# Channel products: units that run through the channels back and forth and share an operand

**Trace summary.** One profiled execution on the slowest core, in us unless ns is written; L12 is line 12 of the kernel. 1 busy time (PEld: TensorE's weight loads), 2 busy tenths in 40 slices (PEclk: granted clock), 3 DMA queues, 4 the chain that ended last, 5 costly groups with the idle time before them and its releaser, 6 DMA issues. The chain is left out here.

```text
span 914.8 us, 16209 instructions
## 1 busy us (share of the span) xinstructions
PE 701.5 (77%) x4371; PEld 504.1 (55%) x4374; DVE 670.7 (73%) x1651; ACT 514.0 (56%) x955; POOL 526.6 (58%) x356
## 2 busy tenths in 40 slices
PE   1777777777777728776878878888776688999995
PEld 0433333333333418666767766777654553788884
DVE  3687878777787720168889888888999984577774
ACT  2456565555656526654667676766645452566663
POOL 2389989899899840056776676667778860000000
PEclk9999999999999978998999999999988899999998
DMA  5157887878788997889999998999698878878843
GB/s 148 46 158 214 229 230 219 236 208 231 208 229 252 315 328 301 354 325 350 328 385 330 365 383 309 363 365 357 211 322 313 295 253 320 340 288 307 307 157 140
DMA packets 187773, 251.97 MB, mean 275 GB/s; under 512 B 7116, under 2 KB 138444, under 8 KB 179788
## 3 DMA queue, kind: packets, MB, share of 16 engines
q1 hardware_dynamic: 186828, 250.70, 81.4%
q10 hardware_dynamic: 896, 0.69, 0.3%
HBM read 150.70 MB, written 100.66 MB: 275 GB/s over the span
## 5 line engine op out<-in xcount | busy, mean ns | idle before, releaser
L614 PE MATMUL psum<-w_proj,rows_turned 64*128 64x320 f32 x1024 | 188.2, 471 | 44.1 <-DVE x L488 13.3
L614 PEld LDWEIGHTS psum<-w_proj,rows_turned 64*128 64x128 f32 x1024 | 84.9, 187 | 125.9 <-DVE x L488 32.5
L564 ACT ACTIVATE two_gates<-psum 128x384 f32<-128x384 f32 x176 | 83.2, 493 | 87.4 <-PE psum L614 87.0
L1058 PE MATMUL psum<-wide 128*128 128x128 f32 x896 | 108.4, 281 | 24.7 <-ACT wide L1148 24.7
L1058 PEld LDWEIGHTS psum<-wide 128*128 128x128 f32 x896 | 105.8, 197 | 25.8 <-issue 25.6
L893 PE MATMUL psum<-squares,v_t 128*128 128x128 f32 x560 | 113.5, 316 | 2.4 <-DVE squares L965 1.0
L1370 POOL TENSOR_TENSOR centred<-big,small 128x512 f32<-128x512 f32 x64 | 65.3, 1042 | 78.3 <-DVE small L1274 78.3
L1359 POOL TENSOR_TENSOR x_centred<-x,small 128x1024 f32<-128x1024 f32 x32 | 60.8, 1901 | 84.5 <-DVE small L1256 84.5
L1100 PE MATMUL psum<-w_out,turned 128*128 128x128 f32 x512 | 75.8, 309 | 43.7 <-ACT turned L1168 43.7
L913 ACT ACTIVATE squares<-psum 128x128 f32<-128x128 f32 x280 | 77.5, 277 | 55.3 <-PE psum L893 44.7
L1100 PEld LDWEIGHTS psum<-w_out,turned 128*128 128x128 f32 x512 | 69.8, 218 | 67.7 <-ACT turned L1168 67.4
(11 more groups left out here) (147 smaller groups left out, 1536.6 us busy)
## 6 DMA issues: line engine op xcount, KB each, us to landing
x_in<-in_x SPq DMA_DIRECT2D x64, 512.0 KB, 6.3
pair<-ab_scratch SPq DMA_DIRECT2D x28, 1024.0 KB, 8.7
wide<-ab_scratch SPq DMA_DIRECT2D x28, 1024.0 KB, 10.7
x_in<-g_scratch SPq DMA_DIRECT2D x32, 512.0 KB, 6.5
x_scratch<-x SPq DMA_DIRECT2D x32, 512.0 KB, 7.0
wx_scratch<-wide SPq DMA_DIRECT2D x30, 512.0 KB, 10.2
g_scratch<-two_gates SPq DMA_DIRECT2D x22, 512.0 KB, 6.8
ab_scratch<-x SPq DMA_DIRECT2D x11, 1024.0 KB, 6.2
```

The lines of the kernel that those rows point to most:

```text
L564: act.activation(gates[u % 3][:, r, :].rearrange("p (t g) -> p t g", t=2), psum[:].rearrange("p a b -> p (a b)")[:, bank * 512:(bank + 2) ...
L614: last = pe.matmul(psum[:, bank + par, 0:PROJ], rows_turned[rows, u % 2, r, :], w_proj[rows, weight_places[par]], start=True, stop=True)
L1058: last = pe.matmul(psum[:, q, c * P:(c + 1) * P], a_rows[:, q, 2 * c + par, :], b_ring[s][:, 4 * q + c, par], start=par == 0, stop=par == 1)
```

**Timings so far.**

- time, median of 3 runs: 918.51 us (917.1 to 919.05)
- the profiled execution's own time: 916.72 us
- its span: 914.8 us
- DVE (VectorE) busy: 670.7 us, 73% of the span
- PE (TensorE) busy: 701.5 us, 77%
- DMA queue q1: 250.70 MB, 81.4% of 16 engines

**Task.**

```python
def _L0_conv_ref(pair_representation, pair_mask, ...):
    z = layer_norm(pair_representation, ln_pair_g, ln_pair_b)
    A = jax.nn.sigmoid(z @ gate1_w + gate1_b) * (z @ linear1_w + linear1_b)
    B = jax.nn.sigmoid(z @ gate2_w + gate2_b) * (z @ linear2_w + linear2_b)
    m = pair_mask[..., None]
    A = A * m
    B = B * m
    G = jax.nn.sigmoid(z @ gate_w + gate_b)
    vals = jnp.einsum('bikc,bjkc->bijc', A, B)
    out = G * (layer_norm(vals, ln_out_g, ln_out_b) @ out_w + out_b)
    return out * m

def _L0_ffn_ref(x, W, V, gamma, beta):
    Wx = jnp.einsum('bti,hi->bth', x, W)
    flat = Wx.reshape(B * T, H)
    mean = jnp.mean(flat, axis=0)
    var = jnp.var(flat, axis=0)
    Wx = ((flat - mean) * jax.lax.rsqrt(var + BN_EPS) * gamma + beta).reshape(B, T, H)
    def step(yt, wx_t):
        yt = jax.nn.sigmoid(wx_t + yt @ V.T)
        return (yt, yt)
    _, ys = jax.lax.scan(step, y0, jnp.swapaxes(Wx, 0, 1))
    return jnp.swapaxes(ys, 0, 1)

x = x + _L0_conv_ref(_ln_c(x), ...)
x = x + _L0_ffn_ref(_ln_t(x), ...)       # on the tokens, reshaped
```

**Modification.** Each unit runs through the eight channel groups in the reverse order of the unit ahead of it, and the order of the units is such that two neighbouring units share either their half of A or their half of B. So the operand that the last groups of a unit left in its slots is used again by the first groups of the next unit: four B loads fall away at the first unit change, two A loads at the second and two B loads at the third. The signals of A and B are separate now, and the blocks of tokens are taken in the order in which the units make them. The loop over the middle steps that make products is written out for all engines, since the slots and channels no longer repeat every two steps.

```diff
--- before.py
+++ after.py
@@ -357,7 +357,8 @@
         UM = 2
         NCG = C // CG
         AHEAD_AB = 3
-        ab_ld = [sem(f"ab_loaded_{s}") for s in range(UM)]
+        a_ld = [sem(f"a_loaded_{s}") for s in range(UM)]
+        b_ld = [sem(f"b_loaded_{s}") for s in range(UM)]
 
         FIRST = 4
         first_ld = [sem(f"first_ab_loaded_{s}") for s in range(FIRST)]
@@ -365,23 +366,70 @@
         ab_slots = [(pair[:, 0:2048], wide[:, 0:2048]), (pair[:, 2048:4096], wide[:, 2048:4096]),
                     (later[0], later[1]), (later[2], later[3])]
 
-        def load_ab(sp, n, s, signal, which=(0, 1)):
-
-            unit, cg = n // NCG, n % NCG
-            if 0 in which:
-                sp.dma_start(ab_slots[s][0], ab_d[:, bass.ds(cg, 1), bass.ds((unit // 2 % 2) * NJ, NJ), :].rearrange(
+        def unit_of(n):
+
+            return n // NCG
+
+        def channels(n):
+
+            return n % NCG if unit_of(n) % 2 == 0 else NCG - 1 - n % NCG
+
+        def a_half(unit):
+            return (unit + 1) // 2 % 2
+
+        def b_half(unit):
+            return unit // 2
+
+        def a_slot(n):
+
+            return n % FIRST if n < NCG else n % 2 if n < 2 * NCG else 1 - n % 2
+
+        def b_slot(n):
+
+            if n < NCG:
+                return n % FIRST
+            if n < NCG + FIRST:
+                return (2 * NCG - 1 - n) % FIRST
+            return 1 - n % 2 if n < 3 * NCG else n % 2
+
+        def a_is_there(n):
+            return n in (2 * NCG, 2 * NCG + 1)
+
+        def b_is_there(n):
+            return NCG <= n < NCG + FIRST or n in (3 * NCG, 3 * NCG + 1)
+
+        def a_loaded(n):
+
+            if n < NCG:
+                return first_ld[n % FIRST], 32 * (n // FIRST) + 32
+            return a_ld[a_slot(n)], 16 * len([m for m in range(NCG, n + 1) if a_slot(m) == a_slot(n) and not a_is_there(m)])
+
+        def b_loaded(n):
+
+            if n < NCG:
+                return first_ld[n % FIRST], 32 * (n // FIRST) + 32
+            if n < NCG + FIRST:
+                return first_ld[b_slot(n)], 64
+            return b_ld[b_slot(n)], 16 * len([m for m in range(NCG, n + 1) if b_slot(m) == b_slot(n) and not b_is_there(m)])
+
+        def load_a(sp, n, signal):
+            unit, cg = unit_of(n), channels(n)
+            sp.dma_start(ab_slots[a_slot(n)][0], ab_d[:, cg:cg + 1, a_half(unit) * NJ:(a_half(unit) + 1) * NJ, :].rearrange(
                 "p o i f -> p (o i f)")).then_inc(signal, 16)
-            if 1 in which:
-                sp.dma_start(ab_slots[s][1].rearrange("p (h f) -> p h f", h=2),
-                         ab_d[:, bass.ds(CG + cg, 1), :, :].rearrange("p o (h q b) f -> p (o h) q (b f)", h=2, q=2)[
-                             :, :, bass.ds(unit % 2, 1), :].rearrange("p h o f -> p h (o f)")).then_inc(signal, 16)
+
+        def load_b(sp, n, signal):
+            unit, cg = unit_of(n), channels(n)
+            q = b_half(unit)
+            sp.dma_start(ab_slots[b_slot(n)][1].rearrange("p (h f) -> p h f", h=2),
+                         ab_d[:, CG + cg:CG + cg + 1, :, :].rearrange("p o (h q b) f -> p (o h) q (b f)", h=2, q=2)[
+                             :, :, q:q + 1, :].rearrange("p h o f -> p h (o f)")).then_inc(signal, 16)
 
         def load_group_ahead(n, part):
 
             def load(sp):
                 for u in range(UP):
                     sp.wait_ge(ab_st[u], 16 * len(range(u, 3 * NB // 4, UP)))
-                load_ab(sp, n, n, first_ld[n], (part,))
+                (load_a, load_b)[part](sp, n, first_ld[n])
             return load
 
         LOAD_STEP = 30
@@ -701,13 +749,21 @@
             return dram[bass.ds(half * HALF, HALF), :, :].rearrange("i (h b j) c -> i h b (j c)", h=2, b=NJ)[
                 :, :, bass.ds(jb, 1), :].rearrange("i h o f -> i h (o f)")
 
+        def image_half(e):
+
+            return (e + NCG) // NJ % 2
+
+        def token_rows(e):
+
+            return e % NCG + NCG * (e // NJ)
+
         def wx_place(e, u):
 
-            return slot["W", e % NJ][:, BLK:2 * BLK] if isinstance(e, int) and e >= NB - 2 else wx_sb[:, u, :]
+            return slot["W", token_rows(e)][:, 0:BLK] if isinstance(e, int) and e >= NB - 2 else wx_sb[:, u, :]
 
         def token_block(dram, e):
 
-            return dram[bass.ds(e % NJ, 1), :, bass.ds(e // NJ % 2, 1), :].rearrange("b p g f -> p (b g f)")
+            return dram[bass.ds(token_rows(e), 1), :, bass.ds(image_half(e), 1), :].rearrange("b p g f -> p (b g f)")
 
         def vals_block(e):
 
@@ -720,11 +776,9 @@
             for it in range(HEAD):
                 for u in range(UM):
                     body(it, u, True)
-            with eng.Fori(HEAD, inner - 1) as it:
+            for it in range(HEAD, inner):
                 for u in range(UM):
                     body(it, u, True)
-            for u in range(UM):
-                body(inner - 1, u, True)
             if last_unit_unrolled:
                 for it in range(inner, NB // UM):
                     for u in range(UM):
@@ -978,18 +1032,22 @@
                 for n in range(AHEAD_AB, NCG):
 
                     after(sp, quad_done, 2 * (n - FIRST) + 2)
-                    load_ab(sp, n, n % FIRST, first_ld[n % FIRST])
+                    load_a(sp, n, first_ld[n % FIRST])
+                    load_b(sp, n, first_ld[n % FIRST])
 
                 sp.wait_ge(quad_done, 2 * (NCG - FIRST) + 2)
-                load_ab(sp, NCG, 0, ab_ld[0])
+                load_a(sp, NCG, a_ld[a_slot(NCG)])
 
                 def body(it0, u0, products):
                     t = UM * it0 + u0
-                    if products and (not isinstance(it0, int) or t + NCG + 1 < NB):
-
-                        sp.wait_ge(quad_done, 2 * (t + NCG - 1) + 2)
-                        sp.sem_inc(taken, 1)
-                        load_ab(sp, t + NCG + 1, (u0 + 1) % UM, ab_ld[(u0 + 1) % UM])
+                    if products and t + NCG + 1 < NB:
+                        n = t + NCG + 1
+
+                        sp.wait_ge(quad_done, 2 * (n - 2) + 2)
+                        if not a_is_there(n):
+                            load_a(sp, n, a_ld[a_slot(n)])
+                        if not b_is_there(n):
+                            load_b(sp, n, b_ld[b_slot(n)])
                     it, u = lag(it0, u0, 7, UM)
                     if exists(it, u, UM, NB):
                         e = UM * it + u
@@ -1003,9 +1061,9 @@
                         after(sp, x2_ready, e - 1)
                         sp.sem_inc(taken, 1)
                         sp.dma_start(x_in[:, u, :].rearrange("p (h f) -> p h f", h=2),
-                                     block_tokens(x[0], e // NJ % 2, e % NJ)).then_inc(x_ld2[u], 16)
+                                     block_tokens(x[0], image_half(e), token_rows(e))).then_inc(x_ld2[u], 16)
                         sp.dma_start(x_in[:, 2 + u, :].rearrange("p (h f) -> p h f", h=2),
-                                     block_tokens(g_d, e // NJ % 2, e % NJ)).then_inc(x_ld2[u], 16)
+                                     block_tokens(g_d, image_half(e), token_rows(e))).then_inc(x_ld2[u], 16)
                     it, u = lag(it0, u0, 2, UM)
                     if exists(it, u, UM, NB):
                         e = UM * it + u
@@ -1032,7 +1090,7 @@
                             sp.wait_ge(v_turn, NB)
                         what = TAIL_LOADS[t - NB - 1]
                         if what in RESIDENT:
-                            sp.dma_start(slot[what][:, 0:BLK], wx_d[what[1], :, 0, :]).then_inc(main_sig.loaded[what], 16)
+                            sp.dma_start(slot[what][:, BLK:2 * BLK], wx_d[what[1], :, 1, :]).then_inc(main_sig.loaded[what], 16)
                         else:
                             load_block(sp, main_sig, what)
                 over_steps(sp, body, True)
@@ -1116,7 +1174,8 @@
                                 pe.wait_ge(quad_out, 2 * NB)
                             hold_clock(pe, 1, 4)
                     if more:
-                        products(UM * it0 + u0 + NCG, u0, ab_ld[u0], 32 * it0 + 32)
+                        n = UM * it0 + u0 + NCG
+                        products(n, b_slot(n), *b_loaded(n))
                 over_steps(pe, body)
                 open_accumulators(pe)
                 normalise_products(pe)
@@ -1134,7 +1193,7 @@
 
                     slot = vals[:, bass.ds((n // NCG) % 2, 1), :, :].rearrange("p o j c -> p (o j) c")
                     act.wait_ge(quad_done, 2 * n + q + 1)
-                    act.activation(slot[:, :, bass.ds((n % NCG) * CG + 4 * q, 4)],
+                    act.activation(slot[:, :, channels(n) * CG + 4 * q:channels(n) * CG + 4 * q + 4],
                                    psum[:, q, :].rearrange("p (c j) -> p j c", c=4), ACT.Copy).then_inc(quad_out, 1)
                 def keep_wx(e, u, q):
 
@@ -1158,7 +1217,8 @@
 
                 def body(it0, u0, more):
                     if more:
```

(10 more changed lines are left out.)

**After the run.** Change in run time: -2.6%.

| | before | after |
|---|---|---|
| time, median | 917.81 us (916.5 to 919.05, 4 runs) | 891.56 us (888.34 to 894.14, 4 runs) |
| ratio after to before | | 0.9735, 95% interval 0.9702 to 0.9767 |
| span of the profiled execution | 914.8 us | 890.9 us |
| queue q1 | 250.70 MB | 242.31 MB |

The kernel became 2.65% faster, 26 us, against the 7 us that were forecast.

The account below looks back on a forecast made before the run. Transfers were taken to bound the steps, with VectorE close behind. Gains of 4.4 us (later unit changes), 2 us (first) and 0.6 us (straight code) made 7 us: 918.5 to 911.5 us, 903 to 918 us 8 times in 10.

Parts of the forecast that it names:

- argued from the bytes: Eight operand loads of 1.05 MB out of 48 removed: 2.9 us each, 23 us in all, if transfers alone set the time.
- The forecast of 7 us: Whole kernel: gains of 4.4, 2 and 0.6 us summed to 7 us, from 918.5 to 911.5 us; faster 0.8.
- the four steps that are a load lighter at the later unit changes: Lightened steps at the later unit changes: 1.1 us gain each, 4.4 us together.
- transfers bound the steps: Steps from about 400 to 680 us: 4.2 MB at 0.354 gives 11.8 us a step, VectorE close behind at about 10.1.
- ScalarE's wait: ScalarE's waits for an operand load: 23.0 us over 14 waits, about 1 us for each of 24 steps.
- a step can't fall below about 10.5 us: A lightened step falls only to what the engines need, about 10.5 us, so the loads' slack isn't banked.
- The four steps at the first unit change: Lightened steps where the pipeline is filling, VectorE busy only 9.9 us of 40, transfers 95% busy: 2 us gain together.
- Straight code: Steps written out instead of looped: some loop ends fall away, 0.6 us gain.
- The slow side: Code fetched through full DMA engines, 0.4 us for each of 16 steps, loads' gain lost to other waits: 924 us; slower 0.09.

**Why the prediction was right in direction and wrong in size.**

**The main cause.** The kernel became faster because ScalarE no longer waits for operand B ahead of an eviction (its copy of a transposed block out of PSUM) that TensorE needs. In the kernel before one semaphore told of both loads, and ScalarE waited for both at the top of each step, though it copies only A; B landed 10.8 us after its issue, A 8.8. Behind that wait in ScalarE's order stood the eviction of the turned block, behind that the output product on TensorE, and behind that the gate on VectorE, an instruction that stands once in each of the 32 steps. Over as many steps VectorE's waits fell from 31.0 to 10.9 us with the change, and those of the gate for the output product from 10.3 to 0.7 us. The change gave A and B signals of their own, in order to load them separately, and ScalarE's wait for B went away with that. With the signals alone split in the kernel before, all loads kept, the time was 0.9758 of it (interval 0.9715 to 0.9802); the whole change gave 0.9735 (0.9702 to 0.9767). With ScalarE's wait for B put back into the changed kernel the time was 0.9943 (0.9921 to 0.9965), and with nothing but that wait and the copy it heads moved behind the eviction in the kernel before, 0.9753 (0.9722 to 0.9784), though ScalarE still waited 17.6 us for B there, of 23.0.

**That it would be faster was right, for a reason that carries little of the gain.** The prediction argued from the bytes. With the eight loads put back into the changed kernel the time was 0.9757 (0.9723 to 0.9791), which can't be told from the 0.9735 with them left out. Only while the wait for B stood did the rest of the change show: 0.9943, some 5 us of 914.23. The forecast of 7 us was near that part; which of the loads, the order and the straight code brought it was not tried one by one, save that straight code alone gave 1.0004. The traces point to the loads: the four steps that are a load lighter at the later unit changes, given 1.1 us each, took 10.2, 13.2, 12.1 and 11.2 us in the kernel before and 10.1, 10.1, 10.0 and 10.1 us with the wait put back, from one trace each. So the forecast priced what the loads save in a kernel that keeps the wait, and this change took the wait away.

**That transfers bound the steps was the step that failed.** The prediction divided a step's 4.2 MB by the 354 GB/s that the DMA engines were moving at 92 to 98% busy, and took 11.8 us as the step's cost (the quotient is 11.9; the steps with products took 11.5). But 354 GB/s was what the kernel asked for at that pace, not what the engines could do. The kernel before itself moved 374 GB/s from 360 to 400 us at 95% busy, and 400 to 427 GB/s in eleven of the 40 slices of 4 us whose mean was 353. With the signals split and all loads kept they moved 395 GB/s, and the whole change showed 409 GB/s over 40 us:

```profile
480.00:520.00 40.00, 35.92 (x257) 29.51 (x256) 37.13 (x83) 32.00 (x40) 31.14 (x28) 1.00 1.03 409
```

A high busy share of DMA engines left room for a tenth more bytes in a second. The Trainium skill, in Perfetto Trace Analysis, section Identifying the Most-Contended Engine, calls the occupancy of 16 DMA engines misleading, and the trace agrees: the share went from between 0.92 and 0.98 only to 1.03, the rate from between 336 and 361 GB/s up to 409 GB/s. The same page of the Trainium skill, section Roofline, lets a core that is alone on its memory take more than its share of 358 GB/s, up to about 435 GB/s; 409 GB/s here is above the one and below the other. DMA: Bandwidth & Descriptors of the Trainium skill, section Where 436 GB/s comes from, has the memory side bind at about 358 GB/s for such transfers; the measured 409 GB/s differs, and the measurement decides.

**ScalarE's wait was read as the size of a price that is paid only in part.** The prediction took its 23.0 us over 14 waits as about 1 us for each step, and let only four later steps have it back, since only those had a load less. It never asked which instruction that waited needed which load: the line was a copy of `pair` (A) into rows, and the wait ended on the load of `wide` from the scratch tensor (B). The row of the wait and the code of its line together say that the wait is for something that the instruction doesn't read, and the diff split the very signal. A second row of the same view, 385 to 645 us, was passed over, TensorE's wait for the eviction behind it, which is the larger:

```profile
PE psum L1100 <- ACT turned L1168: 43.3, 22, 4.5
```

In the steps from 420 to 616 us it fell from 34.7 us to 17.6 with the change, and to 6.0 with only ScalarE's order changed. Before, then after:

```profile
PE psum L1100 <- ACT turned L1168: 34.7, 17, 4.5
```

```profile
PE psum L1158 <- ACT turned L1228: 17.6, 19, 2.7
```

**That a step can't fall below about 10.5 us was nearly right.** The mean step was 11.04 us before and 10.27 after, measured from gate to gate over 31 steps, and it stayed at 10.4 with only the signals split and all loads kept; single steps with products came down to 10.0 us. VectorE is then busy 37 us of 40. This is why the eight loads are worth nothing more once the wait is gone: the steps are then near VectorE's pace either way. What was wrong is which steps come near that floor: most of the 24 with products (10.36 us in the mean, 11.53 before), not four.

**The four steps at the first unit change** were given 2 us together, as the place of a filling pipeline. The first gate came 0.7 us earlier, as it did with only the signals split, and the second 8.5 us behind it in both kernels; that is all they brought. The step behind them was the one to fall: from the second gate to the third it went from 13.4 us to 9.6. Its B is loaded in both kernels, and ScalarE had waited 3.7 us for it. It was the wait again: with only the signals split and every load kept it took 9.6 us too, and with the wait put back and the loads left out 14.0 us.

**Straight code** was given 0.6 us of gain and, as the strongest way to the other side, 0.4 us a step of loss, neither of them from a trace. Alone in the kernel before it measured 1.0004 (0.9984 to 1.0024); neither shows. The slow side counted 16 steps in the loop; the code has 14, and 16 times 0.4 us would have made 924.9 us, not 924.

**What to carry to other kernels.**

Where a wait in the trace is ended by a load that the waiting instruction doesn't read, split the semaphore, or move the instruction behind those that others wait for: here one late operand, waited for at the head of ScalarE's step, held up three engines. Ask of each wait what stands behind it in its engine's order, not how long it is: with 23.0 us of waits for B ahead of the eviction this kernel took 917.8 us, with 17.6 us of them behind it 894.4 us. And take the rate of a "full" DMA for its limit only when the same bytes can't be moved faster with the other waits gone.

**What the runs showed of the hardware.**

TensorE's clock adds to such a wait. In the long step of the kernel before that is shown above, the engine had stood idle for 3.17 us when its 16 output products began, and the granted clock of that stretch was a mix of the two levels, 1.2 and 2.4 GHz (PE's busy time, clock, DMA share, GB/s):

```profile
505.00:510.00 5.00, 3.56 (x27) 1.00 0.99 401
510.00:515.00 5.00, 3.28 (x15) 0.66 1.05 424
```

Read us by us, the clock is 0.50 to 0.51 from 512 to 515 us, the lower level, and 1.00 again from 515 us. The 16 products took 3.59 us there and 2.05 us where the idle time ahead was 1.02 us, in the same kernel:

```profile
488.64 2.05 PE L1100 MATMUL psum<-w_out,turned 128*128 128x128 f32 x16 [1.02 <-ACT turned L1168]
```

So 2.08 us of waiting for B on ScalarE were followed by 1.5 us more on TensorE. In the windows from 440 to 600 us the granted clock was 0.91 to 0.96 before, and 1.00 after.

It was not a single case. From 420 us on, eight groups of 16 output products took 2.46 to 3.78 us instead of 2.05 in the kernel before, 9.1 us more in all, each behind 2.1 to 4.5 us of idle time; in the kernel after it was one, 2.54 us. As an estimate from these durations, at most 8.6 of the 23.9 us came through these longer products; no run parts them from the waits ahead of them. The idle time ahead doesn't settle it alone: in the changed kernel with the wait for B put back, two groups took 2.05 us behind 2.62 and 2.93 us of it.
